# VectorE at most 8 edge tiles ahead of TensorE in the relational layers, in place of 24

**Trace summary.** One profiled execution on the slowest core, in us unless ns is written; L12 is line 12 of the kernel. 1 busy time (PEld: TensorE's weight loads), 2 busy tenths in 40 slices (PEclk: granted clock), 3 DMA queues, 4 the chain that ended last, 5 costly groups with the idle time before them and its releaser, 6 DMA issues.

```text
span 2425.6 us, 33455 instructions
## 1 busy us (share of the span) xinstructions
PE 1835.2 (76%) x9451; PEld 1450.5 (60%) x9451; DVE 1084.8 (45%) x3822; ACT 693.3 (29%) x1628; POOL 1288.5 (53%) x1329
## 2 busy tenths in 40 slices
PE   3146665555599999996988999996899998997272
PEld 3034443333376776774877787784778887885151
DVE  4456776666323333323243433433254545545243
ACT  2133333333233333332222222221332323322020
POOL 0367777777050000002777777772777777772424
PEclk9566675655699999998999899897999999998596
DMA  3762222222500000001444444443344444443455
GB/s 104 235 203 64 63 62 66 63 65 64 184 17 22 1 22 11 1 12 51 119 127 132 133 127 140 130 129 115 115 126 123 137 123 125 127 129 94 165 160 163
DMA packets 164673, 245.56 MB, mean 101 GB/s; under 512 B 32870, under 2 KB 130924, under 8 KB 164124
## 3 DMA queue, kind: packets, MB, share of 16 engines
q0 software_dynamic: 52544, 137.02, 20.9%
q1 hardware_dynamic: 111964, 106.44, 13.7%
HBM read 188.49 MB, written 54.85 MB: 100 GB/s over the span
## 4 chain that ended last, share of the span: by engine, by line
PE 47%; DMA 19%; POOL 13%; DVE 7%; issue 7%; ACT 3%; SPq 2%; DVEq 0%; POOLq 0%; ACTq 0%
PE bank L1198 16%; PE bank L1258 9%; DMA region_m<-h_table,src_idx 7%; POOL region_r L649 6%; POOL region_m L649 6%; DMA region_r<-gat_table,src_idx 5%; PE bank L1097 5%; PE bank L1128 5%; PE bank L1109 4%; SPq L451 2%; DMA region_b<-sorted_x 2%; PE bank L1244 1%; DMA aggr<-region_o 1%; DVE region_b L1497 1%; POOL sorted_x L707 1%
## 5 line engine op out<-in xcount | busy, mean ns | idle before, releaser
L649 POOL DMA_INDIRECT region_m<-h_table,src_idx x782 | 793.3, 1014 | 245.5 <-issue 175.2
L649 POOL DMA_INDIRECT region_r<-gat_table,src_idx x391 | 381.4, 975 | 224.1 <-issue 93.3
L1258 PE MATMUL bank<-region_b,region_m 128*128 128x96 f32 x3128 | 425.2, 289 | 85.2 <-DMA region_m<-h_table,src_idx 78.7
L1258 PEld LDWEIGHTS bank<-region_b,region_m 128*128 128x128 f32 x3128 | 393.9, 201 | 123.5 <-issue 121.9
L1198 PE MATMUL bank<-region_m 128*128 128x256 f32 x1856 | 456.0, 408 | 4.6 <-ACT region_m L887 4.6
L1198 PEld LDWEIGHTS bank<-region_m 128*128 128x128 f32 x1856 | 381.5, 209 | 63.1 <-issue 5.4
L1743 DVE TENSOR_TENSOR region_m<-region_m 128x256 f32<-128x256 f32 x50 | 21.5, 431 | 485.7 <-DMA region_m<-aggr 485.7
L772 ACT ACTIVATE region_b<-region_r,region_b 128x69 f32<-128x69 f32 x391 | 137.1, 353 | 332.5 <-DMA region_r<-gat_table,src_idx 332.2
L1058 PE MATMUL bank<-region_a,region_m 128*65 128x128 f32 x836 | 197.4, 391 | 38.6 <-DVE region_a L1571 31.5
L1777 DVE SCALAR_TENSOR_TENSOR region_b<-iota_n,rel_l,region_a 128x96 f32<-128x96 f32 x782 | 192.5, 312 | 75.6 <-PE bank L1258 61.0
L688 POOL COPY idx<-src_idx 128x1 int32 x2 | 1.1, 560 | 421.7 <-issue 421.7
(11 more groups left out here) (290 smaller groups left out, 2111.0 us busy)
## 6 DMA issues: line engine op xcount, KB each, us to landing
aggr<-region_o SPq DMA_DIRECT2D x4, 3328.0 KB, 28.6
region_m<-aggr SPq DMA_DIRECT2D x100, 128.0 KB
region_m<-h_table,src_idx POOLq DMA_INDIRECT x782, 2.8
sorted_x<-region_o SPq DMA_DIRECT2D x1, 7168.0 KB, 22.9
aggr<-region_m SPq DMA_DIRECT2D x112, 64.0 KB
region_b<-sorted_x SPq DMA_DIRECT2D x56, 128.0 KB, 2.3
sorted_o<-region_a SPq DMA_DIRECT2D x56, 128.0 KB, 1.9
region_m<-h_table SPq DMA_DIRECT2D x50, 128.0 KB, 3.4
```

The lines of the kernel that those rows point to most:

```text
L649: pool.indirect_dma_start(out=out, out_offset=None, in_=table, in_offset=bass.IndirectOffsetOnAxis(ap=at, axis=0)).then_inc(done, 16)
L1258: last = pe.matmul(sums[:, :, bass.ds(first, WL)], ring[:, n % RING, k * P:(k + 1) * P], coefs[:, n % CSL, :, :], start=False, stop=False, ...
```

**Old kernel.**

- median of 3 runs: 2427.0 us (2421.72 to 2430.02)
- profiled execution, its own time: 2427.46 us
- its span in the profile: 2425.6 us
- PE busy: 1835.2 us (76%)
- POOL busy: 1288.5 us (53%)
- DVE busy: 1084.8 us (45%)
- ACT busy: 693.3 us (29%)
- first and last coefficient tile (line 1777) start: 1140.5 and 2191.0 us

**Reference program.**

```python
def _rgcn_layer(x, edge_index, edge_type, edge_attr, basis, att, root, bias):
    n = x.shape[0]                                  # 3125; 16 relations, 8 bases
    weight = jnp.einsum('rb,bio->rio', att, basis)
    H = jnp.einsum('ni,rio->nro', x, weight)
    ...                                             # a loop edge is added for every node
    msg = H[src, et] * ea[:, None]
    summ = jax.ops.segment_sum(msg, dst, num_segments=n)
    cnt = jax.ops.segment_sum(jnp.ones_like(ea), dst, num_segments=n)
    return summ / cnt[:, None] + x @ root + bias

h = x
h_out = _rgcn_layer(h, edge_index, edge_type, edge_attr, basis1, att1, root1, bias1)
h = jax.nn.relu(_layer_norm(h + h_out, ln1_g, ln1_b))
h_out = _rgcn_layer(h, edge_index, edge_type, edge_attr, basis2, att2, root2, bias2)
h = jax.nn.relu(_layer_norm(h + h_out, ln2_g, ln2_b))
```

**Modification.** VectorE waits, ahead of the coefficients of edge tile `n`, until TensorE has used edge tile `n - 8`, where it waited for `n - 24`. The 24 slots of coefficients and their addresses stay as they are.

```diff
 CSL = 24
+AHEAD = 8
 RING = 14
...
                 for h in range(EH):
                     for i in half_group(h):
                         n = l * ET + i
-                        if n >= CSL:
-                            v.wait_ge(e_used, n - CSL + 1)
+                        if n >= AHEAD:
+                            v.wait_ge(e_used, n - AHEAD + 1)
                         v.scalar_tensor_tensor(
                             coefs[:, n % CSL, :, :], iota_n[:, 0:WL].unsqueeze(1).broadcast_to([P, B, WL]),
                             rel_l[:, i:i + 1], coef_l[l][:, i, :].unsqueeze(2).broadcast_to([P, B, WL]),
```

**Estimate beforehand.** The prediction took GpSimd's gathers to set the pace in the relational layers. With nothing removed from the path and 0 to 5 us added, it forecast 2428 us, range 2420 to 2441.

**Outcome.** Faster: a run takes 1.3% less time than it did.

| | before | after |
|---|---|---|
| median | 2424.36 us (2419.58 to 2430.02, 4 runs) | 2391.03 us (2388.48 to 2391.61, 4 runs) |
| profiled execution, its own time | 2427.46 us | 2388.48 us |
| its span in the profile | 2425.6 us | 2386.7 us |
| DVE busy | 1084.8 us | 1136.6 us |
| POOL busy | 1288.5 us | 1248.2 us |

The change made the kernel faster: the ratio is 0.9866, with a 95% interval of 0.9846 to 0.9886, so 1.1 to 1.5%.

What follows compares the result with a forecast made beforehand.

Steps and rivals of the forecast that it cites:

- GpSimd's gathers set the pace, not TensorE: Relational layers: 341 gathers take 342.5 us plus 103.9 us of gaps; TensorE has about 1.3 us to spare per pair.
- VectorE's wait for the returned sums turns into a wait for TensorE: Ahead of tile_out: 188.0 us of waits over 23 tiles become waits for TensorE ahead of the coefficients.
- `tile_out` runs beside the pair's product: In the pair shown, tile_out starts about 2.5 us later; its 6.7 us run beside the 7.10 us product.
- TensorE stalls up to about 1 us a pair for `routed_choice`: Layer two, before the next node tile's turn: routed_choice ends about 8.5 us after the half-group, the product some 7.3 us.
- Sum: Whole kernel: nothing removed from the path, 0 to 5 us added, giving 2428 us.
- The one rival named: About 1 us of stall in each of some 21 pairs is not swallowed, giving 2447 us; slower had chance 0.21.
- same: Outcome class for the whole kernel's time, neither faster nor slower, given a chance of 0.70.

**Why the prediction was wrong.**

The main cause of the measured gain: before, VectorE wrote its coefficient tiles in uninterrupted runs of up to 24 instructions, such a run often held back a gather on GpSimd until 0.82 us after its end, and the gathers set the pace of both relational layers. With VectorE at most 8 tiles ahead the coefficients follow TensorE's steps one by one, the long gathers disappear (32 over 1.2 us before, one after), and the two streams of gathers, first to last start in each layer, shorten by 22.6 and 15.0 us, which is 37.6 of the 38.9 us between the two spans. With the distance left at 24 and each coefficient instruction made to wait for the one in front, the kernel took 2390.3 us, as with the change itself (2391.0 us).

Point by point:

- *GpSimd's gathers set the pace, not TensorE.* Right, and it is the reason for the gain: the gathers together took 41 us less (793.3 us for 782 before, 752.4 after), and their two streams shortened by 37.6 us. In the second layer's stretch the gaps between gathers are 103.9 us before and after, and only the gathers' own time fell, 342.5 to 328.4 us.
- *VectorE's wait for the returned sums turns into a wait for TensorE, and `tile_out` runs beside the pair's product.* Right: over 341 gathers of the second layer 188.0 us became 12.7 and 128.0 us of waits on TensorE came in; `tile_out`, which ends a node tile, and the pair's product start together at 1877.64 us in one pair of the timeline after.
- *TensorE stalls up to about 1 us a pair for `routed_choice`, the choice of experts on VectorE, and this is swallowed.* Right: 8.7 us over 10 times, the longest 1.1 us, and GpSimd's waits on TensorE stay at 0.3 us at most (30.2 us in all before, 30.8 after).
- *Sum: nothing removed from the path, 0 to 5 us added, 2428 us.* This step failed: the path lost 37.6 us. The sum took the gathers' own time, 342.5 us for 341 or 1.0 us each, as fixed. The trace before contradicts that: the 782 gathers had a shortest and a median of 942 and 946 ns and a longest of 4739 ns. A mean of 1014 ns over a median of 946 ns, times 782, is 53 us of delay on the pacing engine, of which the change gave back 41, and the prediction never asked who made it. The run of 14 coefficient instructions in 3.30 us stood among its rows and was used for nothing; its cost was on the other engine.
- *The other side was looked for in stalls only.* The one rival named was slower, 2447 us. A faster time had a chance of 0.09 and no mechanism. These chances count a change from 2% on, so the 1.3% gained still falls under "same", which had 0.70; that rests on where the bound lies and not on the mechanism.

What holds the gather back was narrowed down in the first relational layer: with the comparison operand of the coefficient instruction read from PSUM in that layer alone, at the old distance of 24, the runs stayed (14 in 3.24 us), all 60 gathers that began inside them took 0.94 to 0.95 us, the stream of that layer fell from 517.9 to 493.0 us while the second layer's stayed at 512.8 us (511.2 before), and the kernel took 2405.4 us. So it is neither the run as such nor VectorE being busy, but the run with two tensor inputs in SBUF. The Trainium skill, "SBUF — State Buffer", section "Who interferes with whom", states that a VectorE instruction with two SBUF inputs contends with a GpSimd instruction that reads SBUF. The trace agrees, if the gather's reading of its row indices from SBUF counts as that: its mean is 957 ns in the layer with one SBUF input against 1010 ns in the layer with two. The Trainium skill, same page, section "SBUF: two separate sides", has the shared ports held for the whole instruction; here a gather was held through the rest of a whole run of instructions, in the longest case taking 4.74 us, and let go at the run's end, and the measurement decides.

The reverse was measured too: at 8 ahead, with 14 extra coefficient instructions back to back per pair of half-groups, the kernel took 2452.2 us and had 52 gathers over 1.2 us; with the same instructions spaced by a wait it took 2403.1 us and had two.

Left open: which access of the gather waits (its 0.82 us behind the run, of 0.946 us in all, suggests one near its start), and why gathers that begin in about the first 1.4 us of a run mostly go through at 0.94 to 1.1 us. The 12 us by which the kernel with spaced extra instructions (2403.1 us) lies above the changed kernel (2391.0 us) are also unexplained.

**What to carry to other kernels.**

Where one engine sets the pace, compare the mean of its commonest instruction with the median and the longest: a median of 946 ns under a mean of 1014 ns and a longest of 4739 ns meant 53 us above the median over 782 gathers, of which 41 came back when another engine's runs were broken up. In this kernel work on an engine with time to spare was not free when it was issued in uninterrupted runs beside GpSimd's gathers; spacing it by a wait on the instruction in front (2390.3 us here) or reading one of its two SBUF inputs from PSUM in one layer (493.0 in place of 517.9 us for that layer's gathers) gave the time back with the same amount of work. A limit on how far an engine may run ahead can be a limit on burst length, and should be read as that too.

**What was not expected of the hardware.**

- A gather that was held back was held until the end of a whole run of VectorE instructions with two tensor inputs in SBUF, not until the end of one of them: in the kernel before, 29 gathers ended 0.81 to 0.83 us behind the end of runs of 13, 14, 17 and 24 instructions, taking 1.3 to 4.74 us in place of 0.946 us.
- The small gap that a wait leaves between two such instructions is enough: 14 of them in 5.00 us, each finished before the next, left the gathers beside them at 0.94 to 0.95 us, where 14 in 3.29 us made one take 2.45 us.
